# Attentions, norms, MLPs, cross attentions and routing outside level 1 arranged as three pipelines over chains

### Which function is being tuned?

```python
x = _layernorm(x + _L0_attn_ref(x, ...))        # 16 heads of 8, rope, causal
x = _layernorm(x + _L0_xattn_ref(x, ctx, ...))  # one head against 77 context rows
x = _layernorm(x + _L0_ffn_ref(x, ...))         # shared MLP and 2 of 8 experts
x = _layernorm(x + _L1_attn_ref(x, ...))        # four layers of attention and MLP
x = _layernorm(x + _L1_xattn_ref(x, ctx, ...))  # 16 heads of 8, 77 context rows
x = _layernorm(x + _L1_ffn_ref(x, ...))         # 2 of 8 experts
x = _layernorm(x + _L2_attn_ref(x, ...))        # 16 heads of 8, causal
x = _layernorm(x + _L2_xattn_ref(x, ctx, ...))  # two attentions of 16 heads of 32, each with an MLP, five norms more
x = _layernorm(x + _L2_ffn_ref(x, ...))         # one ternary matrix
x = _layernorm(x + _L3_attn_ref(x, ...))        # 16 heads of 8, causal, relative positions
x = _layernorm(x + _L3_xattn_ref(x, ctx, ...))  # one head against 77 context rows
x = _layernorm(x + _L3_ffn_ref(x, ...))         # attention of 16 heads of 8, then 2 of 8 experts
# each attention:
scores = einsum('bhqd,bhkd->bhqk', q, k) * D ** -0.5
out = einsum('bhqk,bhkd->bhqd', softmax(scores), v)
```

### What was edited?

Three stages of a new kind, `flow`, take the place of all attention, norm, MLP, cross attention and routing stages outside level 1's layers: flow 0 (L0_attn, 32 items), flow 1 (L1_xattn, 32 items) and flow 2 (five attentions of 32 items, in two turns of four chains). A tick takes one item; each chain's other steps have fixed half ticks (slots) counted from the chain's first item, eight slots to a chain's four items. The PSUM banks are shared out anew, the fillers run only in ticks without an item, the combining of level 1's experts runs ahead of flow 2, the second MLP's hidden tile is one for all chains, and the level 2 weights are loaded for two groups at a time.

```diff
+LANES = 2 * CHAINS
+FLOWS = (0, 1, 2,)
+PART_OF = {"L0_attn": 0, "L1_xattn": 1, "L2_attn": 2, "L2_a1": 2, "L2_a2": 2, "L3_attn": 2, "L3_ffn": 2}
...
+HEAD = [(-6, "keys", None), (-5, "queries", None), (-4, "values", None), (12, "out", None)]
+WIDE_HEAD = [(-6, "keys", (0, 1)), (-5, "keys", (2, 3)), (-4, "values", (0, 1)), (-3, "queries", (0, 1)),
+             (-2, "queries", (2, 3)), (-1, "values", (2, 3)), (12, "out", None)]
+STEPS = {
+    "L0_attn": HEAD + [(13, "centre", "L0_attn_ln"), (14, "variance", "L0_attn_ln")] + crossed_steps("L0_xattn", 16)
+    + routing_steps("L0_route", 22, 6),
+    "L1_xattn": HEAD + [(13, "squares", "L1_xattn_ln"), (14, "variance", "L1_xattn_ln")] + routing_steps("L1_route", 15, 6),
+    "L2_attn": HEAD + [(13, "squares", "L2_attn_ln"), (14, "variance", "L2_attn_ln"), (15, "squares", "L2_ln1"),
+                       (16, "variance", "L2_ln1"), (17, "centre", "L2_a1_lnx"), (18, "variance", "L2_a1_lnx")],
...
+    "L2_a1": WIDE_HEAD + [(13, "centre", "L2_a1_ln3"), (14, "variance", "L2_a1_ln3"), (15, "up", "L2_a1_mlp"),
+                          (16, "centre", "L2_a2_lny"), (17, "down", "L2_a1_mlp"), (18, "variance", "L2_a2_lny"),
+                          (19, "centre", "L2_ln2"), (20, "variance", "L2_ln2"),
+                          (21, "centre", "L2_a2_lnx"), (22, "variance", "L2_a2_lnx")],
+    "L2_a2": WIDE_HEAD + [(13, "centre", "L2_a2_ln3"), (14, "variance", "L2_a2_ln3"), (15, "up", "L2_a2_mlp"),
+                          (17, "down", "L2_a2_mlp"), (18, "centre", "L2_xattn_ln"), (19, "variance", "L2_xattn_ln"),
+                          (20, "linear", "L2_ffn"), (21, "squares", "L2_ffn_ln"), (22, "variance", "L2_ffn_ln")],
...
+def flow_visits(flow):
+    if flow < 2:
+        return [(("L0_attn", "L1_xattn")[flow], g, c) for g in range(GROUPS) for c in range(CHAINS)]
+    return [(name, LANES // CHAINS * turn + lane // CHAINS, lane % CHAINS) for turn in range(GROUPS * CHAINS // LANES)
+            for name in ("L2_attn", "L2_a1", "L2_a2", "L3_attn", "L3_ffn") for lane in range(LANES)]
...
+                             "front": (0, 1), "back": (2, 3), "sums": (4,), "rows": (5,), "work": (6, 7),
...
+                    def scores_and_keys(t, rows):
+                        back = BACK_ROWS if rows == FRONT_ROWS else FRONT_ROWS
+                        now, prev = item(t), item(t - 1)
+                        if prev and not keyed(prev[0]):
+                            prev = None
+                        if now:
+                            st, c, s = now
+                            n, nk = st["name"], st["nk"]
+                            if s == 0 and rows == FRONT_ROWS:
+                                queries_arrived(st, c)
+                            for r in rows:
+                                b = bank(("scores", n, c, s, r), ("row_max" if keyed(st) else "probs", (n, c, s, r)), "front")
+                                if st["mask"]:
+                                    nc.tensor.matmul(b[:, 0:4 * nk], identb[:], mask[st["mask"]][:].unsqueeze(1)
+                                                     .to_broadcast([P, 4, P]), start=True, stop=False)
...
+                        if prev:
+                            st, c, s = prev
+                            for r in back:
+                                bank(("keyed", st["name"], c, s, r), ("probsT", (st["name"], c, s, r)), "back")
...
+                                    elif j == 0:
+                                        nc.tensor.matmul(b[:, 0:4 * nk], B["q"][c][g32, s * P:(s + 1) * P],
+                                                         km[c][g32, s, :, 0:nk], start=not st["mask"], stop=True
+                                                         ).then_inc(*made("scores", (n, c, s, r)))
...
+                    for t in flow.ticks:
+                        now, prev, past = item(t), item(t - 1), item(t - 2)
+                        scores_and_keys(t, FRONT_ROWS)
+                        if prev and keyed(prev[0]):
+                            turn_tops(*prev)
+                        if past and keyed(past[0]):
+                            totals(t - 2, *past)
+                        if past and not keyed(past[0]):
+                            turn_spread(t - 2, *past)
+                        if prev and keyed(prev[0]):
+                            shift(*prev, BACK_ROWS)
+                        if past:
+                            attend(t - 2, *past)
+                        if prev and not keyed(prev[0]):
+                            turn(t - 1, *prev, FRONT_ROWS)
+                        if not (now or prev or past):
+                            warm(6, "front")
+                        others(2 * t)
+                        scores_and_keys(t, BACK_ROWS)
+                        if prev and keyed(prev[0]):
+                            shift(*prev, FRONT_ROWS)
+                        if prev and not keyed(prev[0]):
+                            turn(t - 1, *prev, BACK_ROWS)
+                        if not (now or prev or past):
+                            warm(6, "back")
+                        others(2 * t + 1)
...
+                    def exps(t, st, c, s, rows):
+                        n, nk = st["name"], st["nk"]
+                        if rows == FRONT_ROWS:
+                            attended(t - 2)
+                        if st["rel"] and rows == BACK_ROWS:
+                            act.wait_ge(*have("near_shift", (n, c, s)))
+                            nc.scalar.activation(nearexp[t % 2][:], nearexp[t % 2][:], ACT.Exp
+                                                 ).then_inc(*made("near_exp", (n, c, s)))
+                        for r in rows:
+                            act.wait_ge(*have("row_max", (n, c, s, rows[-1] if st["rel"] else r)))
+                            for j in range(4):
+                                ins = nc.scalar.activation(probs[t % 2][:, r, j, 0:nk],
+                                                           banks.where(("scores", n, c, s, r))[:, j * nk:(j + 1) * nk], ACT.Exp,
+                                                           bias=rowmax[t % 2][:, 4 * r + j:4 * r + j + 1],
+                                                           accum_out=expsum[t % 2][:, 4 * r + j:4 * r + j + 1])
+                            ins.then_inc(*made("probs", (n, c, s, r)))
...
+                    def gelus(name, st, c):
+                        mlp = stage_of(name, st["group"], "mlp")
+                        n = mlp["name"]
+                        tables(special[ACT.Gelu])
+                        for m in range(4):
+                            act.wait_ge(*have("hid_raw", (n, c, m)))
+                            nc.scalar.activation(hidden[m], banks.where(("hid_raw", n, c, m))[:, 0:TOK], ACT.Gelu,
+                                                 bias=W(mlp["b1"])[:, m:m + 1]).then_inc(*made("hid", (n, c, m)))
+                        tables(common)
...
+                    for t in flow.ticks:
+                        now, prev, past = item(t), item(t - 1), item(t - 2)
+                        if past and not keyed(past[0]):
+                            take_spread(t - 2, *past)
+                        if prev and keyed(prev[0]):
+                            take_tops(*prev)
+                        if now and not keyed(now[0]):
+                            exps(t, *now, FRONT_ROWS)
+                        if prev and keyed(prev[0]):
+                            exps_keyed(t - 1, *prev, BACK_ROWS)
+                        others(2 * t)
+                        if now and not keyed(now[0]):
+                            exps(t, *now, BACK_ROWS)
+                        if prev and keyed(prev[0]):
+                            exps_keyed(t - 1, *prev, FRONT_ROWS)
+                        if prev and not keyed(prev[0]):
+                            untangle(t - 1, *prev, FRONT_ROWS + BACK_ROWS)
+                        if past and keyed(past[0]):
+                            invert(t - 2, *past)
+                        others(2 * t + 1)
...
+                    def row_max(t, st, c, s, rows):
+                        n, nk = st["name"], st["nk"]
+                        m = rowmax[t % 2]
+                        if rows == FRONT_ROWS and item(t - 2) and not keyed(item(t - 2)[0]):
+                            before, b, i = item(t - 2)
+                            dve.wait_ge(*have("probs", (before["name"], b, i, 3)))
+                        for r in rows:
+                            dve.wait_ge(*have("scores", (n, c, s, r)))
+                            ins = V.tensor_reduce(m[:, 4 * r:4 * r + 4], banks.where(("scores", n, c, s, r))[:, 0:4 * nk]
+                                                  .rearrange("p (j k) -> p j k", j=4), AX_X, ALU.max, negate=True)
...
+                    for t in flow.ticks:
+                        now, prev, past, before = item(t), item(t - 1), item(t - 2), item(t - 3)
+                        if now:
```

(108 more changed lines are left out.)

879 lines of the change are left out of this document (797 added, 82 removed).

### What did one profiled run look like?

One profiled execution on the slowest core, in us unless ns is written; L12 is line 12 of the kernel. 1 busy time (PEld: TensorE's weight loads), 2 busy tenths in 40 slices (PEclk: granted clock), 3 DMA queues, 4 the chain that ended last, 5 costly groups with the idle time before them and its releaser, 6 DMA issues.

```text
span 4653.3 us, 93259 instructions
## 1 busy us (share of the span) xinstructions
PE 4134.9 (89%) x35521; PEld 2442.8 (52%) x35521; DVE 2365.5 (51%) x6356; ACT 2361.5 (51%) x7477; POOL 533.7 (11%) x623
## 2 busy tenths in 40 slices
PE   7888997999999999888998889988899888998896
PEld 3444593555455466574544545445454454454592
DVE  5655325767666543344534555354553645446423
ACT  4666443666766643324544564454644545454342
POOL 0011250000000002251100011000110001100250
PEclk9999998999999997798999999999999999999897
DMA  5000271000000000062000000000000000000272
GB/s 223 18 13 13 80 225 46 8 8 8 8 8 8 1 5 20 16 198 80 15 15 10 6 9 23 15 5 6 10 26 15 1 6 15 6 2 1 79 225 71
DMA packets 109493, 179.94 MB, mean 39 GB/s; under 512 B 13536, under 2 KB 72160, under 8 KB 108928
## 3 DMA queue, kind: packets, MB, share of 16 engines
q1 hardware_dynamic: 94272, 143.84, 10.1%
q0 software_dynamic: 13632, 28.04, 1.7%
q10 hardware_dynamic: 1152, 2.10, 0.1%
HBM read 121.38 MB, written 52.54 MB: 37 GB/s over the span
## 4 chain that ended last, share of the span: by engine, by line
PE 62%; DVE 17%; ACT 12%; issue 4%; DMA 2%; SPq 1%; POOL 1%; DVEq 0%; POOLq 0%; ACTq 0%
PE bank L928 4%; PE bank L769 4%; PE bank L1367 3%; PE bank L1378 3%; PE bank L802 3%; PE bank L1082 3%; PE bank L1066 3%; PE bank L1539 2%; PE bank L945 2%; PE bank L776 2%; ACT probsT L1833 2%; ACT probsT L1700 2%; PE bank L790 2%; ACT work L1766 2%; PE bank L914 2%
## 5 line engine op out<-in xcount | busy, mean ns | idle before, releaser
L1766 ACT ACTIVATE work<-bank,rowmax 128x128 f32<-128x128 f32 x1536 | 537.0, 399 | 89.0 <-DVE rowmax L2341 89.0
L2221 DVE TENSOR_REDUCE rowmax<-bank 128x4 f32<-128x308 f32 (+1 forms) x512 | 277.6, 580 | 315.9 <-PE bank L1071 171.3
L1700 ACT ACTIVATE probsT<-bank 77x512 f32<-77x512 f32 (+1 forms) x512 | 276.6, 591 | 251.8 <-PE bank L1101 251.8
L769 PE MATMUL bank<-mask_causal,identb 128*128 128x512 bf16 x1387 | 373.3, 401 | 18.1 <-DVE qd L2183 8.7
L1766 ACT ACTIVATION_READ_ACCUMULATOR work<-bank,rowmax 128x1 f32 x1536 | 367.8, 239 | 0.0
L2341 DVE TENSOR_REDUCE rowmax<-bank 128x4 f32<-128x512 f32 x384 | 251.3, 686 | 200.0 <-PE bank L928 198.6
L945 PE MATMUL bank<-ident,work 128*128 128x128 f32 x1536 | 240.7, 289 | 90.9 <-DVE probsT L2407 87.6
L945 PEld LDWEIGHTS bank<-ident,work 128*128 128x128 f32 x1536 | 179.6, 146 | 172.3 <-DVE probsT L2407 131.6
L3053 POOL COPY spread<-small 128x2 f32<-128x2 f32 x48 | 9.1, 190 | 2266.3 <-ACT spreadT L1980 2229.5
L3074 POOL DMA_INDIRECT pair_rows<-qd,dest x234 | 223.9, 957 | 242.2 <-DVE qd L2916 196.2
L1833 ACT ACTIVATE probsT<-bank,rowmax 128x128 f32<-128x128 f32 x512 | 180.0, 362 | 121.1 <-DVE rowmax L2495 119.6
(11 more groups left out here) (403 smaller groups left out, 8602.5 us busy)
## 6 DMA issues: line engine op xcount, KB each, us to landing
slot<-in_w_L_ffn SPq DMA_DIRECT2D x78, 578.0 KB
expert_rows<-slot SPq DMA_DIRECT2D x36, 516.0 KB, 6.5
slot<-in_w_L_ffn SPq DMA_DIRECT2D x39, 450.0 KB
qd<-expert_rows SPq DMA_DIRECT2D x117, 129.0 KB
slot<-in_w_stream SPq DMA_DIRECT2D x25, 512.0 KB
back<-pair_rows SPq DMA_DIRECT2D x24, 512.0 KB, 4.1
pair_rows<-qd,dest POOLq DMA_INDIRECT x234
small<-in_w_small SPq DMA_DIRECT2D x1, 2354.5 KB, 8.5
```

Source lines behind the costliest of these rows:

```text
L769: nc.tensor.matmul(b[:], identb[:], mask["causal"][:].unsqueeze(1).to_broadcast([P, 4, P]), start=True, stop=True)
L1700: nc.scalar.activation(probsT[t % 2][0:nk, r, :, :], banks.where(("keyed", n, c, s, r))[0:nk, :] .rearrange("p (j t) -> p j t", j=4), ACT. ...
L1766: ins = nc.scalar.activation(out, raw, ACT.Exp, bias=top, accum_out=expsum[t % 2][:, 4 * r + j:4 * r + j + 1])
L2221: V.tensor_reduce(rowmax[t % 2][:, 4 * r:4 * r + 4], banks.where(("scores", n, c, s, r))[:, 0:4 * nk] .rearrange("p (j k) -> p j k", j=4), ...
```

### How fast was the old version?

| what | value |
|---|---|
| median of 3 runs | 4633.8 us (4632.45 to 4647.74) |
| the profiled execution, its own time | 4655.37 us |
| its span, first to last instruction | 4653.3 us |
| mean granted TensorE clock | 0.949 of full speed |
| busy share of the span: PE, PEld, DVE, ACT, POOL | 89%, 52%, 51%, 51%, 11% |
| chain that ended last, by engine | PE 62%, DVE 17%, ACT 12%, issue 4%, DMA 2% |

### What was expected?

Stage starts and ends, not one engine, were taken as the bound; flow 2 at 768, 1035 and 105 us (1910 against 2065), flow 0 near 500 against 465, flow 1 near 290 gave 4510 us, range 4340 to 4650 us.

### Did it help?

The edit cost 3.7% of the run time.

| | median | against before |
|---|---|---|
| before | 4634.2 us (10 runs) | |
| after | 4810.7 us (9 runs, 4787.2 to 4820.6) | ratio 1.0366, 95% interval 1.0344 to 1.0388 |

First the page of the kernel after: span, busy time by engine, and the granted TensorE clock in forty slices.

The account below looks back on a forecast made before the run.

Parts of the forecast that it names:

- the forecast of the ticks: Flow 2's 160 ticks: 64 of attentions that aren't keyed take 768 us, the other 96 some 1035 us.
- What bounds the kernel: the starts and ends of stages, not one engine: Longest stretch, 2065 us: chains wait for their own heads, norms and MLPs, about 225 us idle; other chains' items fill this.
- The attentions that aren't keyed at 6 us a half tick, 12 a tick: In flow 2, two score banks chain scores, row maximum and eight exponentials: 64 ticks, 768 us; flow 0's 32 ticks, 384 us.
- The keyed attentions at the layers' efficiency, 965 us of TensorE work in 1035 us: Flow 2's other 96 ticks run like level 1's layers, where TensorE is busy 829 of 870 us.
- Useful TensorE work as fixed: Longest stretch: TensorE busy 1840 us, of which 345 us are fillers, so useful work is near 1495 us.
- Filling and draining: Flow 2's ends and the combining now standing alone add about 105 us; flow 0 goes to near 500 us against 465.
- What the sum was set against: Flow 2 with all its ticks and ends: 1910 us against 2065 us for the longest rewritten stretch, 155 less.
- Flow 1 stays as it was: Flow 1's stretch stays near 290 us, its drain eating what it saves.
- The way to the other side, fixed order and table switches, near 4790 us: Late norms and GELU table switches stall every chain: 13 us a tick, flow 2 2185 us; chance of slower 0.16.

### Why was the prediction wrong?

The prediction was 4510 us, with 120 us gained; measured were 4810.7 us, 176 us lost. The cause of the loss is that a tick of the new pipelines takes as long as the old stage needed for an item with all that stood between the stages (69.0 against 69.1 us for the five attentions of a sequence in flow 2), while the pipelines' ends come on top (92 us of the 152 us between the two profiled executions). The largest reason for the long ticks that a run has measured is the score ring cut to two PSUM banks: with a third bank alone the kernel took 4718.9 us, 92 us less.

The step that failed is the forecast of the ticks: 12 us for the attentions that aren't keyed and 10.8 for the keyed ones, 1803 us for flow 2's 160 ticks. They took some 15.0 and 13.0 us, about 195 and 210 us more.

- *What bounds the kernel: the starts and ends of stages, not one engine.* Right as a reading: VectorE and ScalarE are half idle in both kernels. The step from there, that other chains' items would fill the gaps, failed. In flow 2's stretch TensorE's idle time rose from 268 to 410 us; the waits moved into the ticks.
- *The attentions that aren't keyed at 6 us a half tick, 12 a tick.* The mechanism was right and shown: the half tick without other steps was 5.2 us, the loop of scores, maximum and eight exponentials, and a third bank brought it to 3.8. The size was not: other steps made the ticks 13.3 us (L2_attn), 13.9 (flow 0) and 16.8 (L3_attn).
- *The keyed attentions at the layers' efficiency, 965 us of TensorE work in 1035 us.* (Level 1's layers keep TensorE busy 829 of 870 us; that share gives 1013.) The 96 keyed ticks of flow 2 took 14.8, 15.3 and 9.0 us, 13.0 in the mean. In the first turn TensorE was busy 11.2 us of a tick and idle 1.9, where 10.1 and 0.7 were forecast. So about half of the miss is waiting, which the layers, busy 95% of the time, did not show. Of the rest the prediction counted some 0.5 us too little work: before, with the fillers taken off, TensorE was busy 10.5 us a keyed item in the second group of sequences. What is left goes with a clock of 0.87 to 0.93 where it was 0.92 to 1.00. With fillers put into the ticks L2_a1 ran at 0.99 and its tick was still 14.5 us. What each of the waits costs was not taken apart, but for the GELU with its table loads, about 0.5 us a tick in L2_a1 and L2_a2.
- *Useful TensorE work as fixed.* Over flow 2's stretch, fillers taken off, as many matmuls took 1889 us that had taken 1621, at a clock of 0.86 in place of 0.96. By the stretches of the kinds most of this lies in L2_attn and L3_attn, at 0.80 to 0.83, and some 50 us in the keyed attentions (an estimate from the second group of before).
- *Filling and draining.* Under-priced. Ahead of flow 2's first item stand 87 us where 30 stood, for all four groups are combined first. Flow 0's stretch grew by 55 us against 35 forecast; 23 of them lie behind its last item, where the last routing no longer runs under the shared expert, and 26 between its items. This was read from the two traces; no run put it back.
- *What the sum was set against.* The 1910 us forecast for flow 2 hold all its 160 ticks and its ends, and their counterpart before took 2274 us, from 2125 to 4399 us; the prediction set them against 2065 us, the part from 2225 to 4290. Measured were 2359 us, 449 more than the sum. That the time was off by only 300 us is luck: a stretch cut too short hid part of the miss.
- *Flow 1 stays as it was.* Right in size (365 us against 360), but its ticks ran at a clock of 0.68. Four fillers an item there, with a third bank for the other flows and the GELU left out, raised it to 0.95 and took about 36 us off.
- *The way to the other side, fixed order and table switches, near 4790 us.* Its number is what came, at 13.9 us a tick in flow 2 where 13 were named; its reasons are shown in part. Leaving the GELU out with its 32 table loads gave 45 us, but before had 18 such loads. Late norms were not priced: applying them half a tick later cost 92 us (in flow 2, 62 us by the traces, where TensorE then stood waiting for them). The largest measured reason, the score ring, is not among those it named.

With the third bank, with the GELU left out and its table loads with it, and with fillers in flow 1, the kernel took 4638.2 us, the time of before. Those three gains are shown, and they add up. That they are the causes of the loss is shown for the third bank alone: in flow 2's stretch the kernel before has 18 table loads too, and a GELU, its flow 1 was only 5 us shorter, and the ends and the low clock of flow 2 remain under that sum.

On the clock: TensorE's matmuls run at one of two levels (2.4 and 1.2 GHz, 1.00 and 0.50 in the clock's column), and in L2_a2 a fall is seen within one tick. TensorE idles 1.51 us for a norm; the two matmuls before it took 0.78 us, the same two behind it take 1.39, and from 2806 to 2814 us the clock is 0.50. The windows and TensorE's instructions there (start, length, line):

```profile
2770.00:2802.00 32.00, 29.11 (x400) 15.91 (x394) 12.03 (x26) 20.02 (x36) 0.00 (x0) 1.00 0.01 2
...
2810.00:2814.00 4.00, 4.00 (x42) 2.55 (x43) 0.00 (x0) 1.08 (x2) 0.00 (x0) 0.50 0.00 0
```

```profile
2780.77 1.98 PE L1949 MATMUL bank<-u,slot 128*128 128x512 f32 x4 [2.08 <-ACT back L2706]
...
2802.28 0.78 PE L1858 MATMUL bank<-hn,slot 64*128 64x308 f32 x2
2804.57 1.39 PE L1858 MATMUL bank<-hn,slot 64*128 64x308 f32 x2 [1.51 <-ACT back L2676]
```

That the wait alone brings the fall is not shown: 24 us earlier TensorE idled 2.08 us, and the clock stayed at 1.00.

The Trainium skill, in "TensorE: Matmul & The Clock Gate" (section "HAM oscillation — how this bites in real kernels"), says that in a kernel whose matmuls wait for data after every burst the clock drops to half again and again. The trace shows such falls behind waits in flow 2, though not behind each; in flow 1 waits do not suffice as the reason, for there TensorE was busy 272.6 of 299.4 us and the clock was still 0.68.

On the tables: a load took 1283 ns in every trace. The Trainium skill, in "ScalarE: Activation LUTs" (section "What ACT_TABLE_LOAD costs"), has the same 1283 ns and about 2.66 us for a whole switch with its drain; by it 32 loads would be 85 us, an estimate, and 45 were measured. The trace shows no such drain: ahead of its 34 loads in flow 2's stretch ScalarE sat idle 0.6 us in all.

### What carries over to other kernels?

Before a stage is turned into a pipeline, write out the loop that ties one tick to the next (bank, scores, maximum, exponentials, bank) and count the buffers it needs: a ring that holds just one half tick turns three half-idle engines into one serial chain. Ticks gain only where other chains' steps have slack; with a dependent step in the very next slot, a delay stalls the engine that runs in order, and all chains with it. Fillers are no waste by themselves: when they are taken out, price the useful matmuls again at the clock that will then be granted. And set a sum that holds every tick and both ends against the whole of what it replaces, cut at the same events.

### What did the runs show of the hardware that was not expected?

TensorE can be busy and still run slowly: in flow 1, made mostly of matmuls on 32 rows or into 32 columns, it was busy for 91% of the time at a granted clock of 0.68, and the items came faster (8.41 us a tick) when four wide matmuls of no use were put into each, at a clock of 0.95. Without these, flow 1's same instructions took 9.5, 9.7 and 10.2 us a tick in three kernels that differ only elsewhere, at 0.70, 0.68 and 0.62: the clock of a stretch is not set by its own instructions alone. And fillers that raise the clock need not pay: with two of them a keyed item and ten any other, the clock of the other flows' attentions rose by 0.04 to 0.06 (L2_a2's went from 0.87 to 0.85 in its first turn and 0.90 in its second), while all their ticks but L2_a1's grew by 0.3 to 1.4 us.
